# A ring of eight instead of four batches of gathered rows, with other counts of batches at its places of use

**Trace summary.** One profiled execution on the slowest core, in us unless ns is written; L12 is line 12 of the kernel. 1 busy time (PEld: TensorE's weight loads), 2 busy tenths in 40 slices (PEclk: granted clock), 3 DMA queues, 4 the chain that ended last, 5 costly groups with the idle time before them and its releaser, 6 DMA issues. The chain is left out here.

```text
span 2859.4 us, 35968 instructions
## 1 busy us (share of the span) xinstructions
PE 1811.0 (63%) x13318; PEld 1422.2 (50%) x13318; DVE 1420.5 (50%) x3621; ACT 678.5 (24%) x1460; POOL 1130.9 (40%) x1157
## 2 busy tenths in 40 slices
PE   2777661675477377764576558533659678564678
PEld 1766441455366355644566556533559543353434
DVE  3344247426513922369449764100565679366554
ACT  2222132222213122332130003100300157243322
POOL 3110001476777677747756885776010000000000
PEclk9666665655555565555555555555579669755579
DMA  5100000111122121111211111121000000100000
GB/s 195 65 29 1 8 1 12 35 52 40 51 54 53 40 54 52 50 30 47 77 40 32 42 44 41 53 53 50 1 1 1 1 0 1 36 1 1 1 0 4
DMA packets 42303, 96.51 MB, mean 34 GB/s; under 512 B 20206, under 2 KB 22958, under 8 KB 40729
## 3 DMA queue, kind: packets, MB, share of 16 engines
q0 software_dynamic: 33280, 68.22, 9.1%
q1 hardware_dynamic: 5432, 23.82, 2.3%
q10 hardware_dynamic: 3425, 2.27, 0.3%
HBM read 93.97 MB, written 0.27 MB: 33 GB/s over the span
## 5 line engine op out<-in xcount | busy, mean ns | idle before, releaser
L325 POOL DMA_INDIRECT beside_got<-in_f_table,beside_idxT x1040 | 1054.7, 1014 | 610.2 <-issue 307.8
L336 PE MATMUL beside_sums<-beside_spread,beside_got 128*128 128x8 f32 x2080 | 449.5, 349 | 372.1 <-DMA beside_got<-in_f_table,beside_idxT 293.7
L336 PEld LDWEIGHTS beside_sums<-beside_spread,beside_got 128*128 128x128 f32 x2080 | 437.7, 314 | 395.0 <-issue 384.3
L344 ACT COPY beside_f_kv<-beside_sums 128x40 f32<-128x40 f32 x208 | 40.7, 196 | 795.8 <-PE beside_sums L336 795.8
L1451 PE MATMUL f_edges_c<-f_edges_hot 128*104 128x260 bf16 x960 | 112.2, 281 | 30.9 <-DVE f_edges_hot L1501 30.6
L604 DVE TENSOR_TENSOR f_z<-f_s,tower_causal 65x520 f32<-65x520 f32 x16 | 11.1, 695 | 242.6 <-PE f_s L475 242.6
L1451 PEld LDWEIGHTS f_edges_c<-f_edges_hot 128*104 128x104 bf16 x960 | 110.6, 130 | 32.6 <-DVE f_edges_hot L1501 31.4
L1928 PE MATMUL tok_c<-tok_pt,tok_xt 128*128 128x32 f32 x512 | 107.6, 393 | 10.1 <-ACT tok_pt L1967 10.1
L1928 PEld LDWEIGHTS tok_c<-tok_pt,tok_xt 128*128 128x128 f32 x512 | 106.5, 323 | 12.1 <-ACT tok_pt L1967 12.1
L1169 DVE TENSOR_TENSOR f_hist_hot_hi<-f_hist_digits,beside_digit 128x1518 bf16<-128x1518 bf16 x45 | 78.1, 1735 | 41.1 <-PE f_hist_h L1130 41.1
L1869 POOL COPY tok_xr<-images 128x512 f32<-128x512 f32 x56 | 42.5, 808 | 140.3 <-PE tok_s L1912 139.9
(11 more groups left out here) (504 smaller groups left out, 3667.4 us busy)
## 6 DMA issues: line engine op xcount, KB each, us to landing
beside_got<-in_f_table,beside_idxT POOLq DMA_INDIRECT x1040
images<-in_x SPq DMA_DIRECT2D x8, 2048.0 KB
w_f_w<-in_f_w SPq DMA_DIRECT2D x1, 1536.0 KB
beside_src<-in_f_src SPq DMA_DIRECT2D x1, 1024.0 KB
beside_dst<-in_f_dst SPq DMA_DIRECT2D x1, 1024.0 KB
w_tok_wv<-in_tok_wv SPq DMA_DIRECT2D x1, 512.0 KB
w_a_wkv<-in_a_wkv ACTq DMA_DIRECT2D x1, 512.0 KB
w_f_keys<-in_f_keys ACTq DMA_DIRECT2D x1, 512.0 KB, 3.2
```

The lines of the kernel that those rows point to most:

```text
L325: pool.indirect_dma_start(out=self.got[:, n % RING * BT + k, :], out_offset=None, in_=self.table, in_offset=bass.IndirectOffsetOnAxis(ap=s ...
L336: mm = self.nc.tensor.matmul(self.sums[:, k * 8:(k + 1) * 8], self.got[:, n % RING * BT + k, :], self.spread[:, (n * BT + k) % (SLOTS * TP ...
L344: self.nc.scalar.copy(self.kv[:, :, n * BT:(n + 1) * BT], self.sums[:, 0:BT * 8].rearrange("p (n h) -> p h n", h=8)).then_inc(self.saved, 1)
```

**Timings so far.**

- time, median of 3: 2856.94 us
- profiled execution, its own time: 2861.09 us
- its span: 2859.4 us
- TensorE matmul busy: 1811.0 us (63%)
- VectorE busy: 1420.5 us (50%)
- GpSimd busy: 1130.9 us (40%)
- ScalarE busy: 678.5 us (24%)
- mean granted TensorE clock: 0.621
- index lists written, tiles 0 to 8, start: 483.3, 518.3, 720.3, 766.4, 968.2, 1014.8, 1307.8, 1354.3, 1400.0 us

**Reference program.**

```python
q = (x @ Wq_pk).reshape(b, n, P, HEADS, DIM_KEY).transpose(2, 0, 1, 3, 4)
sim = jnp.einsum('pbnhd,pkhd->pbnhk', q, pk_keys)
scores, idx = jax.lax.top_k(sim, PK_TOPK)
...
score = (scores[0][..., :, None] + scores[1][..., None, :]).reshape(b, n, HEADS, PK_TOPK * PK_TOPK)
final_scores, pk_idx = jax.lax.top_k(score, FINAL_TOPK)
final_indices = jnp.take_along_axis(index, pk_idx, axis=-1)
final_scores = jax.nn.softmax(final_scores, axis=-1)
# then, for each token and head: the sums over the 16 rows of
# keys_table[final_indices] and values_table[final_indices], by final_scores;
# these are the keys and values of a causal attention over the tokens
```

**Patch.** The ring holds eight batches. `weigh` puts up to three batches side by side in the bank of sums and waits for the copy once for each call; `keep_kv` copies all batches of one such call with one instruction. Key finding takes 3, 2 and 3 batches a tile instead of 7 one by one; the attentions of `after_keys` take (2, 1, 2, 1) for their four images instead of (1, 1, 1, 1); the histogram takes one batch in two of three steps (30 of 45) instead of three of five (27 of 45). Copies of a call's sums stand at the same places as before, but in key finding one copy now comes ahead of `widen`.

```diff
-RING = 4
+RING = 8
...
     def weigh(self, pe, count):
-        for _ in range(min(count, self.batches - self.n_weighed)):
+
+        count = min(count, self.batches - self.n_weighed)
+        for j in range(count):
             n = self.n_weighed
             pe.wait_ge(self.spread_ready, self.tiles_of(n))
-            if n:
-                pe.wait_ge(self.saved, n)
+            if j == 0 and self.beats:
+                pe.wait_ge(self.saved, len(self.beats))
             pe.wait_ge(self.gathered[n % RING], (n // RING + 1) * 16 * BT)
             for k in range(BT):
-                mm = self.nc.tensor.matmul(self.sums[:, k * 8:(k + 1) * 8], self.got[:, n % RING * BT + k, :], self.spread[:, (n * BT + k) % (SLOTS * TP), :], start=True, stop=True)
+                mm = self.nc.tensor.matmul(self.sums[:, (j * BT + k) * 8:(j * BT + k + 1) * 8], self.got[:, n % RING * BT + k, :],
+                                           self.spread[:, (n * BT + k) % (SLOTS * TP), :], start=True, stop=True)
             mm.then_inc(self.weighed, 1)
             self.n_weighed += 1
-
-    def keep_kv(self, act, count):
-        for _ in range(min(count, self.batches - self.n_saved)):
-            n = self.n_saved
-            act.wait_ge(self.weighed, n + 1)
-            self.nc.scalar.copy(self.kv[:, :, n * BT:(n + 1) * BT], self.sums[:, 0:BT * 8].rearrange("p (n h) -> p h n", h=8)).then_inc(self.saved, 1)
-            self.n_saved += 1
+        if count:
+            self.beats.append(count)
+
+    def keep_kv(self, act):
+
+        if self.beats_saved < len(self.beats):
+            n, count = self.n_saved, self.beats[self.beats_saved]
+            act.wait_ge(self.weighed, n + count)
+            self.nc.scalar.copy(self.kv[:, :, n * BT:(n + count) * BT], self.sums[:, 0:count * BT * 8].rearrange("p (n h) -> p h n", h=8)).then_inc(self.saved, 1)
+            self.n_saved += count
+            self.beats_saved += 1
...
# catch_up: one batch a call
-            keys.weigh(pe, count)
+            for _ in range(count):
+                keys.weigh(pe, 1)
...
# best_keys, TensorE
-                of.weigh(pe, 7)
+                for count in (3, 2, 3):
+                    of.weigh(pe, count)
...
# best_keys, ScalarE
+                of.keep_kv(act)
                 widen(i)
-                of.keep_kv(act, 5)
+                of.keep_kv(act)
                 soften(i)
-                of.keep_kv(act, 2)
+                of.keep_kv(act)
                 take(i)
...
# edge_histogram, TensorE (ScalarE likewise)
-                keys_of.weigh(pe, 1 - k % 5 % 2)
+                if k % 3 < 2:
+                    keys_of.weigh(pe, 1)
...
# after_keys, both attentions
-                attention_rows(... images, None, (1, 1, 1, 1), keys, heads=8, hp=64 ...
+                attention_rows(... images, None, (2, 1, 2, 1), keys, heads=8, hp=64 ...
```

More of the change, by code:

```diff
@@ L302, in __init__ @@
         self.n_weighed = self.n_saved = 0
+        self.beats, self.beats_saved = [], 0
         self.batches = 0
@@ L357, in _ @@
         def _(pe):
-            keys.weigh(pe, count)
+            for _ in range(count):
+                keys.weigh(pe, 1)
         @on(nc.scalar)
         def _(act):
-            keys.keep_kv(act, count)
+            for _ in range(count):
+                keys.keep_kv(act)
 def norm_group(nc, tag, src, dst, c, ones, eps_col, keys, low=None, eps=1e-5):
@@ L387, in _ @@
             nc.scalar.activation(std[:, :], var_ps[:, 0:W], ACT.Sqrt, bias=eps_col[:, 0:1]).then_inc(s["std"], 1)
-            keys.keep_kv(act, 1)
+            keys.keep_kv(act)
         @on(nc.vector)
@@ L582, in _ @@
                 if keys_of:
-                    keys_of.keep_kv(act, beats[m])
+                    keys_of.keep_kv(act)
         @on(nc.vector)
@@ L820, in _ @@
         def _(act):
-            keys_of.keep_kv(act, 1)
+            keys_of.keep_kv(act)
             act.wait_ge(s["shifted"], 1)
@@ L905, in _ @@
                     last(m - 1)
-                keys_of.weigh(pe, min(m, 1))
+                if m:
+                    keys_of.weigh(pe, 1)
             last(M - 1)
@@ L919, in _ @@
                 nc.scalar.activation(h2[0:n2[m], m % 2, :], p2[m % 2][0:n2[m], 0:GT], ACT.Relu, bias=b2[m]).then_inc(s["second_saved"], 1)
-                keys_of.keep_kv(act, min(m, 1))
+                if m:
+                    keys_of.keep_kv(act)
         @on(nc.vector)
@@ L1137, in _ @@
             for k in range(steps):
-                keys_of.keep_kv(act, 1 - k % 5 % 2)
+                if k % 3 < 2:
+                    keys_of.keep_kv(act)
         @on(nc.vector)
@@ L2210, in after_keys @@
                 images = range(g * GROUP, (g + 1) * GROUP)
-                attention_rows(nc, f"f1_{g}", x_tall, h, w1["f1_wq"], None, w1["f1_wo"], ident, images, None, (1, 1, 1, 1), keys, heads=8, hp=64, scale=64.0 ** -0.5, kv=kv,
+                attention_rows(nc, f"f1_{g}", x_tall, h, w1["f1_wq"], None, w1["f1_wo"], ident, images, None, (2, 1, 2, 1), keys, heads=8, hp=64, scale=64.0 ** -0.5, kv=kv,
                                bias=causal[:, :].unsqueeze(1).unsqueeze(1).to_broadcast([N, 2, 4, N]))
                 norm_group(nc, f"a2_ln{g}", h, x, g, ones, eps_col, keys, low=x_low)
-                attention_rows(nc, f"a2_{g}", x_tall, h, w2["a2_wqk"], w2["a2_wv"], w2["a2_wo"], ident, images, a2_keys, (1, 1, 1, 1), keys, heads=8, hp=32, scale=8.0 ** -0.5, keys=128,
+                attention_rows(nc, f"a2_{g}", x_tall, h, w2["a2_wqk"], w2["a2_wv"], w2["a2_wo"], ident, images, a2_keys, (2, 1, 2, 1), keys, heads=8, hp=32, scale=8.0 ** -0.5, keys=128,
                                bo=w2["a2_bo"][:, 0:1], bias=window[:, :].unsqueeze(1).unsqueeze(1).to_broadcast([N, 2, 4, 128]))
```

**Estimate beforehand.** The prediction took GpSimd's gathers as the bound: 149 us of ring waits less 20 us of remaining stalls, less a few microseconds lost elsewhere, gave 2857 - 123 = 2734 us, with 8 in 10 between 2706 and 2785 us.

**After the run.** Change in run time: -3.7%.

The changed kernel takes 2753.38 us (median of four, 2746.6 to 2756.86) against 2857.26 us before (median of four, 2850.44 to 2864.82): a ratio of 0.9633, 95% interval 0.9602 to 0.9664. That is 103.9 us less, inside the predicted range and 19 us above the predicted time. In a second job it took 2747.87 us against 2859.86 us (median of seven), a ratio of 0.9619 (0.958 to 0.9659). One of those seven runs, 2890.12 us, was a slow one, which the ratio leaves out.

What follows compares the result with a forecast made beforehand.

Steps and rivals of the forecast that it cites:

- GpSimd's issues set the pace, TensorE's waits for rows are slack: Gather stretch, 484.0 to 1994.8 us: GpSimd's 149.3 us of ring waits are on the path, TensorE's 293.7 us for rows are not.
- Without waits for rows TensorE would be through near 1706 us: TensorE's work up to the last catch-up: 2000 us less 294 us of waits for gathered rows.
- GpSimd's floor: Earliest start of GpSimd's last gather without ring waits: 484 + 1055 issuing + 308 in gaps = 1847 us.
- Some 20 us of stalls would stay: GpSimd's ring waits: about 20 us remain where the ring has already filled before a stretch that takes little.
- 149 us less about 26 us for stalls and small losses, 123 us in all: Whole kernel: 149 - 20 = 129 us less before the last catch-up, a few microseconds lost elsewhere, so 2857 - 123 = 2734 us.
- The price of an issue is the same when GpSimd no longer waits: GpSimd's gathers: unstated assumption that issue time stays 1054.7 us once the ring waits go.
- Larger counts keep TensorE draining at about the rate of the gathers: Key finding 8 for 7 a tile, an attention 6 for 4, histogram 30 for 27: TensorE's intake about matches the gathers.
- Fewer and wider copies are off the path: ScalarE's evictions of the sums: having fewer and wider ones does not affect the time.
- The indices are there in time: Index lists for the gathers: tile 6's list starts at 1307.8 us, GpSimd would want it at about 1394 us.
- The strongest objection: Attentions and histogram: larger counts delay their work past the last gather, 149 + 20 us return, 2877 us; chance of slower 0.02.

**Why the prediction was right, and which of its terms were off.**

The main cause is as forecast. GpSimd issues 1040 gathers one behind the other, and in the kernel before it stood still for 149.3 us because all four places of the ring were full (the ring holds the batches of gathered rows that TensorE has not summed yet). With eight places and the larger counts (more batches summed at each of TensorE's places of use) it stands still for 2.1 us. The stretch from its first to its last gather shrank from 1510.8 to 1390.2 us, and the rest of the kernel comes behind it: the whole change took 2753.4 us against 2857.3 us, 103.9 us less. With the ring of eight alone, and nothing else changed, the kernel took 2757.3 us against 2861.3 us, 104.0 us less. So the depth of the ring gives most of the gain. These two pairs come from different jobs, between which the medians of one kernel differ by up to 9.4 us, and a smaller part of the larger counts is hidden in that: in one job, ring and larger counts with single sums took 2738.0 us, 19.3 us less than the ring alone, and in four profiles with ring and larger counts the stretch of the gathers is 1386.6 to 1394.5 us against 1408.5 us with the ring alone.

Point by point:

- **GpSimd's issues set the pace, TensorE's waits for rows are slack.** Right in direction. With a fifth of the gathers left out (208 issues and their gaps, some 277 us of GpSimd's time) the changed kernel went down by some 130 us to 2621.4 us.
- **Without waits for rows TensorE would be through near 1706 us.** This step failed. With a fifth of the gathers gone, its waits for rows were 9.2 us and its last sum was still at 1752.8 us. The subtraction of 294 us took every wait for rows as recoverable, while other waits stood behind them: the one for VectorE's key finding grew from 86.3 to 139.3 us, and idle time before sums whose rows had landed grew from 9.6 to 52.6 us. The forecast did not suffer, as GpSimd's floor, 1847 us by the prediction and 1882.2 us as measured, was later than TensorE's end in either sum.
- **Some 20 us of stalls would stay.** Too many: 2.1 us stayed. With the old counts and the ring of eight 31.2 us stayed, so the larger counts do remove stalls.
- **149 us less about 26 us for stalls and small losses, 123 us in all.** Measured were 103.9 us. The prediction subtracted 20 us for stalls and 6 us for small losses. The stalls took 18 us less than that. Missing from the sum was a larger term: GpSimd's busy time rose by 19.8 us and its gaps by 6.7 us for the same 1040 gathers. The two errors have opposite signs and partly cancelled, which is luck. The missing term turns 147.2 us less waiting into 120.6 us of stretch, and the profiled spans differ by 110.1 us. Between these two lie 8.0 us by which the first gather started later and 2.5 us behind the last one. The first gather comes after work that the change does not touch; between 350 and 400 us TensorE's granted clock was 0.70 in the profile before and 0.53, near its lower level of 1.2 GHz, in the one after, and over the first 480 us its matmuls were busy for 290.1 and 303.5 us. Over all profiled kernels the first gather starts between 482.2 and 492.0 us. The last 6 us lie between the profiled executions (2861.09 and 2751.31 us) and the medians.
- **The price of an issue is the same when GpSimd no longer waits.** The prediction assumed this without saying so, and it failed by the 19.8 us. The traces show where they lie. Of the issues that overlapped no VectorE instruction none took over 1.1 us, before or after. Issues that overlapped VectorE instructions of the two-operand kind (TENSOR_TENSOR and SCALAR_TENSOR_TENSOR) outside the histogram rose from 288 to 348, and what they took above 0.944 us each from 27.6 to 41.3 us; in the histogram the same excess rose from 41.5 to 47.9 us. All other issues changed by 0.3 us.
- **Larger counts keep TensorE draining at about the rate of the gathers.** Right: the wait for the ring is 31.2 us without them and 2.1 us with them. Alone, with the ring of four and the side-by-side sums, they took the kernel to 2795.2 us, 66.1 us less. On top of the ring of eight they mainly moved waits from the last catch-up (where TensorE sums the batches that are still missing before the last images' attention) into the histogram and the attentions: VectorE's wait in the last catch-up was 184.4 us with the ring alone and 67.2 us with everything, and VectorE went on at 1901.2 and 1892.7 us.
- **Fewer and wider copies are off the path.** No run speaks against it: with ring and counts but single sums and copies (208 instead of 143) the kernel took 2747.4 us, beside 2747.9 us for the changed kernel on the same chip.
- **The indices are there in time.** Right: after the first list GpSimd waited for none.

The strongest objection, that waits inside the attentions and the histogram put their work off until after the last gather, came true only in its first half. The starts of the histogram's comparisons ran from 1513.9 to 1718.9 us with the large counts and from 1456.6 to 1612.5 us with the small ones and the same ring. But 67.2 us of waiting were still left in the last catch-up, so no work of a phase came to stand behind the gathers.

**What to carry to other kernels.**

Where a producer and a consumer both wait for each other, take the producer's floor first (issue time and gaps, without its waits for room) and compare it with the stretch; the difference, 149 us here, bounds what a deeper ring can give. It gave less, 120.6 us of stretch, as the producer's own work became dearer once it ran without a stop. A ring that covered the longest single stall gave most of it here; a series of stalls (31.2 us, none over 11.9 us) was left, and went down to 2.1 to 11.1 us with larger counts at the consumer's places of use. How the intake is spread mattered less than the ring's depth, since most of what the consumer doesn't wait for on the way it waits for at the end. A wait on the other side is not slack by its full length: leaving out part of the producer's work shows how much of it covers other waits, here about half.

**What the runs showed of the hardware.**

An issue of a gather by GpSimd isn't of a fixed price. The median over the stretch is 0.94 us. In the histogram, where VectorE compares two bf16 operands in SBUF, 129 issues of the changed kernel took 169.7 us, 1.32 us each. In order of time, GpSimd in the changed kernel (start, us, instruction, idle before):

```profile
1600.08 0.94 POOL L326 DMA_INDIRECT beside_got<-in_f_table,beside_idxT  x1 [0.30 <-issue]
1601.33 2.42 POOL L326 DMA_INDIRECT beside_got<-in_f_table,beside_idxT  x1 [0.30 <-issue]
...
1613.73 0.95 POOL L326 DMA_INDIRECT beside_got<-in_f_table,beside_idxT  x1 [0.30 <-issue]
1614.98 0.94 POOL L326 DMA_INDIRECT beside_got<-in_f_table,beside_idxT  x1 [0.30 <-issue]
1616.23 0.94 POOL L326 DMA_INDIRECT beside_got<-in_f_table,beside_idxT  x1 [0.30 <-issue]
1617.48 2.46 POOL L326 DMA_INDIRECT beside_got<-in_f_table,beside_idxT  x1 [0.30 <-issue]
```

VectorE in the same microseconds:

```profile
1601.20 1.74 DVE L1185 TENSOR_TENSOR f_hist_hot_hi<-f_hist_digits,beside_digit 128x1518 bf16<-128x1518 bf16 x1 [4.73 <-PE f_hist_h L1144]
1602.85 1.69 DVE L1185 TENSOR_TENSOR f_hist_hot_lo<-f_hist_digits,beside_digit 128x1472 bf16<-128x1472 bf16 x1
...
1617.39 1.74 DVE L1185 TENSOR_TENSOR f_hist_hot_hi<-f_hist_digits,beside_digit 128x1518 bf16<-128x1518 bf16 x1 [4.78 <-PE f_hist_h L1144]
```

The two issues that begin 0.1 us after the start of a comparison take 2.42 and 2.46 us, and the three ahead of the second one, while VectorE waits 4.78 us for TensorE, take 0.94 or 0.95 us. The Trainium skill, page "GPSIMD Engine Reference", section "Key points", says that GpSimd shares its SBUF interfaces with VectorE and contends with its instructions that run in a two-port mode or have two SBUF inputs. The trace agrees for these comparisons, which have two SBUF inputs. The durations of VectorE's instructions don't change with it. In the changed kernel the TENSOR_TENSOR on a 65x520 f32 tile with two SBUF inputs (`a_z` from `a_z` and `a_stat`) took 696 ns in the median of the 28 that no issue overlapped and 697 ns in the median of the 36 that one did. So here GpSimd alone pays.

The 19.8 us more of issue time lie beside such instructions too. The kernel before and the changed kernel compare as follows, from the overlap in time of GpSimd's issues with VectorE's instructions:

| issues | before: number, of these over 1.1 us, excess | after |
|---|---|---|
| outside the histogram, no VectorE instruction beside them | 477, 0, -0.2 us | 375, 0, -0.2 us |
| outside it, only other VectorE instructions | 162, 4, 4.1 us | 188, 4, 3.8 us |
| outside it, TENSOR_TENSOR or SCALAR_TENSOR_TENSOR | 288, 33, 27.6 us | 348, 56, 41.3 us |
| in the histogram | 113, 86, 41.5 us | 129, 91, 47.9 us |
| all | 1040, 123, 72.9 us | 1040, 151, 92.7 us |

The excess is what the issues took above 0.944 us each. A GpSimd that no longer stands still has more of its issues beside such instructions of VectorE. The overlap in time is what the traces show; no run took VectorE's instructions away.

The spread between jobs is of a size with small effects here. The kernel with ring, counts and single sums had medians of 2738.0 and 2747.4 us in two jobs on different chips, while the kernel before had 2861.3 and 2859.9 us. Had the two variants not been run side by side, 15 us would have been put down to side-by-side sums.
